# Switch stage of a mixed attention and expert kernel: rows carry the raw token, and finished tiles go to memory by indirect writes

## The edit

Sorted rows grow from 128 to 132 floats: the raw token, its rstd, its shift (minus mean times rstd), its weighted share and its token number. ScalarE normalises each sorted tile when it is used. The up matmul is turned round: VectorE copies the 128x512 up weights of the tile's expert to a fixed place, TensorE multiplies them as four stationary blocks, the hidden tile comes out transposed, and the four transposes and their copy go; gelu runs as four 128x128 pieces that add the bias themselves. VectorE takes the xT copy over from ScalarE, and adds the bias, the share and the raw token. GpSimd writes each finished tile by one indirect DMA to its token rows in memory (a ring of 4 buffers). The sorted store, the 32 gathers and the 32 adds to X are gone; WholeAttention loads each group of X from memory, and is unrolled on TensorE, ScalarE, VectorE and GpSimd, without TensorE's small gate matmuls.

```diff
 class WholeAttention:
-        run_groups(pe, prologue, body, lambda: None)
+        run_unrolled(prologue, body, lambda: None)
     (the same for ScalarE and VectorE; GpSimd's Fori becomes a Python loop; pe_gate calls removed)
         def normalise(n):
+            if n < GROUPS:
+                dve.wait_ge(s[f"got{n}"], past[f"got{n}"] + 16)
     def sync(self, sp):
+        def bring(g):
+            at = slice(g * TPG, (g + 1) * TPG)
+            sp.dma_start(k.X[:, at, :], k.x_dram[:, at, :]).then_inc(s[f"got{g}"], 16)
+
+        bring(0)
+        bring(1)
         for g in range(GROUPS):
             load(g, g % 2)
+            if g + 2 < GROUPS:
+                bring(g + 2)
 class Switch:
     def tensor(self, pe):
-        def up(j, e):
-            at_least(pe, s["biased"], j - 1, past["biased"])
-            pe.matmul(k.bank[2 + j % 2][:, :], self.at(f"xT{j % 2}"), up_w[:, bass.ds(e * F1, F1)],
-                      start=True, stop=True).then_inc(s["up"], 1)
-        def turn_hidden(j):
-            for f in range(F1 // P):
-                last = pe.transpose(k.bank[4 + j % 2][:, f * P:(f + 1) * P],
-                                    self.at(f"hid{j % 2}")[:, f * P:(f + 1) * P], ident)
+        def up(j):
+            pe.wait_ge(s["fetched"], past["fetched"] + j + 1)
+            at_least(pe, s["hid"], j - 1, past["hid"])
+            for f in range(F1 // P):
+                last = pe.matmul(k.bank[2 + j % 2][:, f * P:(f + 1) * P], self.at(f"up{j % 2}")[:, f * P:(f + 1) * P],
+                                 self.at(f"xT{j % 2}"), start=True, stop=True)
+            last.then_inc(s["up"], 1)
     def scalar(self, act):
+        def normalise(j):
+            at_least(act, s["xTp"], j - 1, past["xTp"])
+            act.activation(self.at(f"sx{j % 2}"), self.sorted(j, "x"), ACT.Identity, bias=self.sorted(j, "shift"),
+                           scale=self.sorted(j, "rstd")).then_inc(s["sxn"], 1)
+        def gelu(j, e):
+            act.wait_ge(s["up"], past["up"] + j + 1)
             at_least(act, s["y"], j - 1, past["y"])
+            for f in range(F1 // P):
+                at = slice(f * P, (f + 1) * P)
+                last = act.activation(self.at(f"hid{j % 2}")[:, at], k.bank[2 + j % 2][:, at], ACT.Gelu_apprx_tanh,
+                                      bias=self.at("b1")[:, bass.ds(e * (F1 // P) + f, 1)])
     def vector(self, dve):
+        def turned(j):
+            dve.wait_ge(s["xTp"], past["xTp"] + j + 1)
+            dve.tensor_copy(self.at(f"xT{j % 2}"), k.bank[j % 2][:, 0:P]).then_inc(s["xT"], 1)
+        def fetch(j):
             e = dve.value_load(self.owner(j), min_val=0, max_val=E1 - 1)
+            at_least(dve, s["up"], j - 1, past["up"])
+            dve.tensor_copy(self.at(f"up{j % 2}"), k.arena_b[:, bass.ds(e * F1, F1)]).then_inc(s["fetched"], 1)
             return e
         def keep(j, e):
             dve.wait_ge(s["y"], past["y"] + j + 1)
+            dve.tensor_tensor(self.at(f"pre{j % 2}")[:, 0:D], k.bank[6 + j % 2][:, 0:P], self.at("b2")[:, bass.ds(e * D, D)],
+                              ALU.add)
+            dve.drain()
+            i = j % self.RING
+            if j >= self.RING:
+                dve.wait_ge(s[f"f1_back{i}"], past[f"f1_back{i}"] + 16 * (j // self.RING))
+            dve.scalar_tensor_tensor(out=self.at(f"result{i}"), in0=self.at(f"pre{j % 2}")[:, 0:D],
+                                     scalar=self.sorted(j, "share"), in1=self.sorted(j, "x"), op0=ALU.mult, op1=ALU.add)\
+                .then_inc(s["Y"], 1)
         for j in range(SLOT_TILES + 2):
             if j < SLOT_TILES:
-                owner[j] = bias(j)
+                owner[j] = fetch(j)
+                turned(j)
             if j >= 2:
                 keep(j - 2, owner[j - 2])
-        for t in range(TILES):
-            add(t)
     def gpsimd(self, pool):
+            pool.tensor_copy(self.rows()[:, at, 0:D], k.X[:, at, :]).then_inc(s["f1_raw"], 1)
         for t in range(TILES):
             (scatter of row t to sorted_dram, as before, now 132 floats wide)
-        pool.wait_ge(s["stored"], past["stored"] + 16 * len(self.chunks()))
-        for t in range(TILES):
-            pool.indirect_dma_start(self.rows(t), None, k.results_dram, bass.IndirectOffsetOnAxis(slot[:, t:t + 1], 0))\
-                .then_inc(s[f"back{t // 8}"], 16)
+        for j in range(SLOT_TILES):
+            i = j % self.RING
+            pool.wait_ge(s["Y"], past["Y"] + j + 1)
+            pool.indirect_dma_start(k.x_rows, bass.IndirectOffsetOnAxis(self.sorted(j, "id").bitcast(I32), 0),
+                                    self.at(f"result{i}"), None, bounds_check=B * S - 1, oob_is_err=False)\
+                .then_inc(s[f"f1_back{i}"], 16)
     def sync(self, sp):
-        for a, b in self.chunks():
-            sp.wait_ge(s["Y"], past["Y"] + b)
-            sp.dma_start(k.results_dram[a * P:b * P, :].rearrange("(j p) d -> p j d", p=P),
-                         self.at("sorted")[:, a * D:b * D].rearrange("p (j d) -> p j d", d=D)).then_inc(s["stored"], 16)
```

More of the change, by code:

```diff
@@ L647, in __init__ @@
                                  "pT", "PT", "out", "X")} | {n: 8 * GROUPS for n in ("ctx0", "ctx1", "values0",
-                                                                                  "values1")})
+                                                                                  "values1")}
+            | {f"got{g}": 16 for g in range(GROUPS)})
     def tensor(self, pe):
@@ L680, in back @@
             at_least(pe, s["PT"], g, past["PT"])
-            pe_gate(pe, k)
             for c in range(TPG):
@@ L741, in body @@
                 exp(g + 1, 1 - gp)
-        run_groups(act, prologue, body, lambda: None)
+        run_unrolled(prologue, body, lambda: None)
     def vector(self, dve):
@@ L794, in body @@
             add(g, gp)
-        run_groups(dve, prologue, body, lambda: None)
+        run_unrolled(prologue, body, lambda: None)
     def gpsimd(self, pool):
         k, s, past = self.k, self.s, self.past
-        layer_rstd(pool, k, 0, s, past)
-        with pool.Fori(1, GROUPS + 1) as g:
+        for g in range(GROUPS + 1):
             layer_rstd(pool, k, g, s, past)
@@ L1196 @@
 class Switch:
-    CHUNK = 10
+    CHUNK, RING = 10, 4
     def __init__(self, k):
@@ L1211, in __init__ @@
              "chosen": 1, "counts": 1, "kept": 1, "places": 1, "slots": 1, "owner": 1, "sent": 16 * TILES,
-             "xT": n, "xTp": n, "up": n, "biased": n, "hid": n, "pT": n, "hidT": n, "y": n, "Y": n,
-             "tables": 32, "stored": 16 * len(self.chunks())}
-            | {f"sorted{i}": 16 for i in range(len(self.chunks()))} | {f"back{i}": 8 * 16 for i in range(4)})
+             "sxn": n, "xT": n, "xTp": n, "up": n, "fetched": n, "hid": n, "y": n, "Y": n, "f1_rows": 1,
+             "f1_raw": GROUPS, "tables": 48}
+            | {f"sorted{i}": 16 for i in range(len(self.chunks()))}
+            | {f"f1_back{i}": 16 * len(range(i, n, self.RING)) for i in range(self.RING)})
         self.gate = ATT_W(k.att_w, "switch")
@@ L1230, in tensor @@
         ident = CONST(k.const, "ident")
-        up_w, down_w = k.arena_b[:, 0:E1 * F1], k.arena_b[:, E1 * F1:2 * E1 * F1]
+        down_w = k.arena_b[:, E1 * F1:2 * E1 * F1]
         def turn_tokens(n):
@@ L1236, in turn_tokens @@
             for c in range(TPG):
-                last = pe.transpose(k.bank[n % 2][:, c * P:(c + 1) * P], self.rows(n * TPG + c), ident)
+                last = pe.transpose(k.bank[n % 2][:, c * P:(c + 1) * P], k.xn[:, c, :], ident)
             last.then_inc(s["lnT"], 1)
@@ L1250, in places @@
             mark = self.at("mark")
-            pe.wait_ge(s["tables"], past["tables"] + 32)
+            pe.wait_ge(s["tables"], past["tables"] + 48)
             pe.wait_ge(s["chosen"], past["chosen"] + 1)
@@ L1267, in turn, with down @@
         def turn(j):
-            i = j // self.CHUNK
-            if j % self.CHUNK == 0:
-                pe.wait_ge(s[f"sorted{i}"], past[f"sorted{i}"] + 16)
+            pe.wait_ge(s["sxn"], past["sxn"] + j + 1)
             at_least(pe, s["xT"], j - 1, past["xT"])
-            pe.transpose(k.bank[j % 2][:, 0:P], self.sorted(j), ident).then_inc(s["xTp"], 1)
-        def up(j, e):
+            pe.transpose(k.bank[j % 2][:, 0:P], self.at(f"sx{j % 2}"), ident).then_inc(s["xTp"], 1)
+        def up(j):
             pe.wait_ge(s["xT"], past["xT"] + j + 1)
-            at_least(pe, s["biased"], j - 1, past["biased"])
-            pe.matmul(k.bank[2 + j % 2][:, :], self.at(f"xT{j % 2}"), up_w[:, bass.ds(e * F1, F1)],
-                      start=True, stop=True).then_inc(s["up"], 1)
-        def turn_hidden(j):
-            pe.wait_ge(s["hid"], past["hid"] + j + 1)
-            at_least(pe, s["hidT"], j - 1, past["hidT"])
-            for f in range(F1 // P):
-                last = pe.transpose(k.bank[4 + j % 2][:, f * P:(f + 1) * P],
```

(119 more changed lines are left out.)

1 line of the change is left out of this document (removed).

## The program it belongs to

```python
x = x + jnp.tanh(g_ffn[1]) * _L1_ffn_ref(_layernorm(x, axis=-1), switch_w, switch_b, w1, b1, w2, b2)
x = x + jnp.tanh(g_xattn[2]) * _L2_xattn_ref(_layernorm(x, axis=-1), ctx_1024, ctx_1024, mask, W1, b1, W2, b2)

def _L1_ffn_ref(x, switch_w, switch_b, w1, b1, w2, b2):      # E, F = 8, 512; D = 128
    t = x.reshape(-1, d)
    route_prob = jax.nn.softmax(t @ switch_w + switch_b, axis=-1)
    route_prob_max, routes = jnp.max(route_prob, axis=-1), jnp.argmax(route_prob, axis=-1)
    for e in range(n_experts):
        y = jax.nn.gelu(t @ w1[e] + b1[e]) @ w2[e] + b2[e]
        out = jnp.where((routes == e)[:, None], y, out)
    return (out * route_prob_max[:, None]).reshape(b, s, d)

def _L2_xattn_ref(q, k, v1, mask, W1, b1, W2, b2):           # one head of width 128
    qk = jnp.einsum('bqd,bkd->bqk', proj(q), proj(k)) * scale + mask
    return jnp.einsum('bqk,bkd->bqd', jax.nn.softmax(qk, axis=-1), v1)
```

## The kernel as it stood

| what | value |
|---|---|
| median of three runs | 2076.48 us |
| the profiled execution | 2079.32 us, span 2077.2 us |
| busy shares of the span | TensorE 79%, VectorE 64%, ScalarE 36%, GpSimd 24% |
| Switch: first VectorE work; first scatter; first sorted tile on TensorE | 961.37; 999.67; 1045.53 us |
| Switch: scatter DMAs on GpSimd, from one to the next | 1.26 us |
| WholeAttention: VectorE from one group to the next | 7.17 us for the group outside the loop, 7.37 to 7.50 us inside it |
| ScalarE, 128x128, read on chip with per-row scale and bias (Mixture part) | 489 ns |
| ScalarE, 128x128 copy out of PSUM (Switch part) | 0.27 us |
| VectorE, copy of 128x512 on chip (Mixture part) | 388 ns |
| VectorE, add of a 128x128 PSUM tile (Switch part) | 0.29 us |
| GpSimd, issue of one indirect write to the output (Mixture part) | 983 ns |

### Its profile

The page is one execution under the profiler, slowest core; times in us unless marked ns, Lnnn a source line. Parts: engine busy times, 40 slices in busy tenths (PEclk is TensorE's granted clock), DMA queues, the critical chain, the costliest instruction groups (busy, mean ns, idle before and its releaser), DMA issues.

```text
span 2077.2 us, 40097 instructions
## 1 busy us (share of the span) xinstructions
PE 1634.8 (79%) x13714; PEld 1204.5 (58%) x13714; DVE 1333.4 (64%) x3503; ACT 741.6 (36%) x1317; POOL 498.3 (24%) x609
## 2 busy tenths in 40 slices
PE   5998688979999997997189076777799710999998
PEld 3666255557888884666067043444466610888887
DVE  4776477767667766887133276777688784566564
ACT  2554144432333323663045041222366300444443
POOL 3231233310000002431500613434343206011111
PEclk9999699989999998997589597878899755999999
DMA  2041000000000000041021220000000002100000
GB/s 99 12 144 61 0 2 2 1 1 1 1 0 0 0 0 21 18 166 61 38 66 38 60 62 1 1 0 0 21 17 7 10 0 83 45 9 8 10 9 8
DMA packets 36963, 56.22 MB, mean 27 GB/s; under 512 B 3382, under 2 KB 28345, under 8 KB 35648
## 3 DMA queue, kind: packets, MB, share of 16 engines
q1 hardware_dynamic: 32032, 44.79, 6.6%
q0 software_dynamic: 4768, 9.25, 1.4%
HBM read 38.36 MB, written 15.99 MB: 26 GB/s over the span
## 4 chain that ended last, share of the span: by engine, by line
PE 57%; DVE 17%; issue 9%; DVEq 6%; POOL 5%; ACT 3%; DMA 2%; POOLq 1%; ACTq 0%; SPq 0%
PE psum L1051 4%; PE psum L221 4%; PE psum L1890 3%; PE psum L209 3%; PE psum L197 3%; PE psum L118 3%; PE psum L1847 2%; PE psum L1846 2%; PE psum L191 2%; PE psum L1848 2%; PE psum L119 2%; PE psum L120 2%; PE psum L248 2%; DVE psum L433 2%; DVEq L432 2%
## 5 line engine op out<-in xcount | busy, mean ns | idle before, releaser
L601 POOL TENSOR_TENSOR rstd<-veps,minus_half 128x4 f32<-128x4 f32 x62 | 62.7, 1011 | 600.6 <-DVE veps L594 295.9
L431 DVE TENSOR_REDUCE top<-psum 128x16 f32<-128x1024 f32 x128 | 156.1, 1220 | 53.2 <-PE psum L197 52.9
L555 POOL TENSOR_SCALAR work<-work,const,zero 128x512 f32<-128x512 f32 x240 | 186.7, 794 | 0.0
L364 ACT ACTIVATE work<-psum 128x1024 f32<-128x1024 f32 x128 | 131.3, 1026 | 151.3 <-DVE psum L433 150.4
L357 ACT ACTIVATE work<-psum 128x512 f32<-128x512 f32 x256 | 138.9, 595 | 115.3 <-PE psum L209 114.9
L433 DVE TENSOR_TENSOR psum<-psum,top 128x1024 f32<-128x1024 f32 x128 | 157.8, 1233 | 9.9 <-issue 0.4
L221 PEld LDWEIGHTS psum<-Vblk,work 128*64 128x64 f32 x4096 | 130.5, 138 | 41.7 <-issue 22.5
L197 PE MATMUL psum<-work 64*64 64x512 f32 x1024 | 148.0, 651 | 5.1 <-issue 3.2
L221 PE MATMUL psum<-Vblk,work 128*64 128x64 f32 x4096 | 146.6, 225 | 5.4 <-DVE work L445 5.2
L209 PEld LDWEIGHTS psum<-const,work 128*128 128x128 f32 x1024 | 116.1, 143 | 59.5 <-issue 48.9
L1090 ACT ACTIVATE work<-psum 128x512 f32<-128x512 f32 x128 | 75.7, 597 | 195.9 <-PE psum L120 195.0
(11 more groups left out here) (379 smaller groups left out, 3466.3 us busy)
## 6 DMA issues: line engine op xcount, KB each, us to landing
work<-ctx_t_dram SPq DMA_DIRECT2D x32, 256.0 KB, 2.8
arena_b<-f_w_dram SPq DMA_DIRECT2D x2, 2048.0 KB, 11.1
arena_a<-f_w_dram SPq DMA_DIRECT2D x2, 1984.0 KB, 19.6
arena_a<-f_w_dram SPq DMA_DIRECT2D x2, 1536.0 KB, 12.4
mixed_dram<-blank SPq DMA_DIRECT2D x3, 900.0 KB, 10.1
arena_b<-mixed_dram SPq DMA_DIRECT2D x3, 900.0 KB, 7.4
work<-f_b_dram SPq DMA_DIRECT2D x1, 2560.0 KB, 10.7
X<-x_dram SPq DMA_DIRECT2D x1, 2048.0 KB, 12.8
```

Source lines behind the costliest of these rows:

```text
L431: dve.tensor_reduce(top, sc, AX_X, ALU.max)
L555: last = pool.tensor_scalar(k.Kblk[gp][:, :, h, :], src, CONST(k.const, "head")[:, h:h + 1], k.zero[:, 0:1], ALU.mult, ALU.add)
```

## On the chip

Run time went down by 2.3%.

The changed kernel takes 2030.05 us (median of 4 runs, 2028.33 to 2031.71), the kernel before beside it 2077.55 us (4 runs). The ratio is 0.9771 with a 95% interval of 0.9754 to 0.9788: 47.5 us less. The profiled execution of the changed kernel took 2028.33 us, its span is 2026.5 us.

A forecast was written before the change was run, and what follows sets the result against it. TensorE was taken to set the tiles' pitch, with only DMA traffic running at the Switch part's end. The sum was 2076.5 - 41 - 13 - 1 - 1.5 + 2 = 2022 us, between 2008 and 2038.

The forecast's parts named there:

- the way back: End of the Switch part: 49.1 us of gathers and adds were to shrink to about 8 us, so 41 us go.
- the tiles: Switch part's 39 tiles: without transposes the pitch falls from 2.30 to 1.97 us, 39 x 0.33 giving 13 us.
- The remainder of the way back: After the last tile: issue, landing and semaphores of its indirect write, then the first group of X, about 8 us.
- some 1.2 us of semaphores: End of the Switch part: semaphore time on the path of the last tile's indirect write, some 1.2 us.
- 1 us at the end: End of the Switch tile loop: one pipeline step less, about 1 us gained.
- The pitch: Time per Switch tile: TensorE needs 1.86 to 1.9 us, VectorE is close, so 1.97 us was taken.
- the prediction's four terms: VectorE's work per Switch tile: 0.39 + 0.25 + 0.29 + 0.28 us, plus a drain and a register load.
- a gelu piece: ScalarE in each Switch tile: 0.49 us plus four pieces of at most 0.27 us each, below 1.9 us.
- WholeAttention was put at 1 to 2 us less: WholeAttention: VectorE's work and a GpSimd wait pace it; unrolling returns only the loop's 0.2 us a group, 1 to 2 us.
- The costs of wider rows, a late last normalise and extra GpSimd copies: Added costs: wider rows, a last normalise waiting for the single xn buffer, and extra GpSimd copies, about 2 us together.
- The strongest way to end slower: Switch tiles: small gaps lower TensorE's clock, 1.9 us of matmul takes 3.8, about 2092 us; given little, slower overall 0.02.

## Afterwards

### Why the prediction was right, and what it mis-sized

The prediction said 2022 us within 2008 to 2038; the changed kernel takes 2030.05 us. Direction and main cause were right, the gain was put at 54.5 us and is 47.5 us. Two terms of the sum were too large in the same direction: the way back by 3.7 us and the tiles by 4.5 us. The others came out within 0.2 us of the forecast.

**The main cause, as forecast, is that the way back at the end of the Switch part is gone.** Before the change nothing but the store of the last results, 32 gathers of 1.25 us each and 32 adds ran in the 49.2 us between the last tile and the next part. Afterwards each tile's results leave by an indirect write while later tiles compute, and 11.9 us are left: 37.3 us less, of 46.6 us by the stretches and 47.5 us by the medians. With the store, the gathers and the adds alone left out of the kernel before, and the old tiles and loops kept, the time fell from 2076.43 to 2029.98 us, and the next part began 0.14 us after the last tile. Hardly anything had been hidden in the gap: the next part grew by 0.8 us.

**The remainder of the way back was put at about 8 us; it is 11.9 us.** The step that failed is "some 1.2 us of semaphores" between the landing of the last write and the load of X, a term for which the prediction names no row. The write's landing (2.3 us) and the load (2.8 us) came as forecast, but GpSimd's drain in between took 5.87 us. With a memset in place of this drain, 6.2 us were left of the 11.9 us and the kernel took 2025.29 us; the drain of the next part then took 6.93 us in place of 1.11 us, hidden under VectorE's work. So the cost fell on whichever drain came first after the indirect writes, and it counted only where nothing covered it.

The trace before showed this size. The first two lines are its last gather and last adds, over at 1183.6 and 1187.4 us, and yet the part ended with GpSimd's drain at 1188.91 us; the third is the drain at the end of the program, behind 32 indirect scatters and the 37 indirect writes of the output, for which GpSimd also waits first (ns, then start us):

```profile
1182.66 0.94 POOL L1508 DMA_INDIRECT work<-results_dram,work  x1 [0.30 <-issue]
1185.18 2.19 DVE L1468 SCALAR_TENSOR_TENSOR X<-work,X 128x128 f32<-128x128 f32 x8 [7.85 <-DMA work<-results_dram,work]
```
```profile
L2310 POOLq DRAIN  x1: 5697/5697/5697, 2070.7 to 2070.7; - x1
```

That drain takes 5.70 us, the seven drains of parts without indirect DMAs 0.98 to 1.15 us. The prediction counted the microseconds behind the last gather as gathers. The Trainium skill, "DMA: Bandwidth & Descriptors", section "Anatomy of one DMA", gives a DMA issued by GpSimd a fixed cost of about 2.0 us, most of it the write's receipt; the 2.1 to 2.3 us measured here from issue to landing agree.

**The tiles were put at 13 us plus 1 us at the end; they gave 9.5 us.** TensorE's own work per tile came out as forecast, 1.89 us, but two terms were off:
- The pitch, from one tile to the next, was taken as 1.97 us on the ground that each engine's sum stays below TensorE's 1.86 to 1.9 us. It is 2.03 us. The sums do stay below (VectorE 1.76 us with its register load, where the prediction's four terms added up to 1.21 us); what counts is a ring over two tiles: down matmul, two adds, register load, two copies, up matmul, down matmul, 4.02 us. Moving VectorE's register load out of the ring gave 1.99 us, taking TensorE's register load away as well gave 1.893 us. 36 tiles at 0.276 us less, where 0.33 us for 39 was forecast, are 9.9 in place of 12.9 us.
- The start of the loop was left out. ScalarE loads the gelu's table (1.28 us) once in this part. Before, that was over by 1048.3 us, under the first up matmul, and the first gelu began at 1049.44 us:

```profile
1047.02 1.28 ACT L1348 ACT_TABLE_LOAD   x1
...
1049.44 0.63 ACT L1348 ACTIVATE work<-work 128x512 f32<-128x512 f32 x1 [1.14 <-DVE work L1455]
```

Now ScalarE waits 1.78 us for the first up matmul and loads then, as its timeline shows:

```profile
1044.05 1.07 ACT L1351 ACTIVATE work<-work 128x128 f32<-128x128 f32 x2 [0.31 <-issue]
1046.90 1.28 ACT L1359 ACT_TABLE_LOAD   x1 [1.78 <-PE psum L1286]
1048.20 1.14 ACT L1359 ACTIVATE work<-psum,work 128x128 f32<-128x128 f32 x4
```

From the first up matmul to the third took 4.52 us before and takes 6.12 us now: 1.6 us lost. That the table load is the cause is read from these rows; no run took it away. The end of the loop (up matmul of the 39th tile to the last add) gave 1.1 us back, as forecast. Together: 9.9 - 1.6 + 1.1 = 9.4 of the 9.5 us.

One size was wrong without an effect: a gelu piece was put at 0.27 us at most, by a copy of the same shape. It takes 0.37 us on average, but four in a row overlap and take 1.14 us, near the 1.08 us forecast for them. The piece differs from the copy in its function and in a bias read from on-chip memory; no run separates the two. The Trainium skill, "ScalarE: Activation LUTs", section "What ACT_TABLE_LOAD costs", gives 280 ns + 0.833 ns per element for an instruction whose bias is read so, by which an estimate for a 128-wide piece is 387 ns; the 368 ns of this trace (a mean of 156) lie near it. The same section gives about 1283 ns for a table load, and the 1.28 us here agree.

**WholeAttention was put at 1 to 2 us less; its stretch is 1.6 us shorter.** With the unrolling alone added to the kernel before, the stretch shrank by 1.3 us (66.43 to 65.11 us), while the whole kernel took 2077.44 beside 2076.43 us: a gain of 1 to 2 us is too small to be seen in whole runs. The loads of X from memory cost nothing behind the first group; most groups take 7.12 to 7.16 us with them or without.

**The costs of wider rows, a late last normalise and extra GpSimd copies, put at about 2 us, came out as 1.8 us:** 0.6 us in the front, where the last normalise waits 1.28 us for the single buffer of normalised rows, and 1.2 us between the first scatter and the first up matmul, with wider rows and a normalise of 0.55 us ahead of the first transpose.

**The strongest way to end slower did not come.** It was that small gaps in every tile make TensorE's clock fall to its lower level, for about 2092 us. TensorE's granted clock over the tile loop is 0.97 of full speed, and 1.00 between 1050.9 and 1124.0 us. Only the first two up matmuls, behind TensorE's long wait for the sorted rows, ran at 0.50, the 1.2 GHz level: 1.91 us each, where later ones take 1.06 us. The gaps of 0.1 to 0.2 us a tile never brought it down to the 1.2 GHz level.

What stays open is why GpSimd's drain is long behind indirect DMAs, how far it grows with their number, and which part of TensorE's register work delays the transposes.

### What to carry to other kernels

When an engine waits for a gather of results in token order before anything else can go on, let each finished tile write itself to its rows, and let the next stage load from there: here 49 us of exposed way back became 12 us. In a tile loop that is tuned to one engine, don't stop at the engines' sums; follow one result through every engine's own order of work until it returns to where it started, over as many tiles as that takes, and count register loads and first-use table loads in it. If an engine has waited for its DMAs' semaphores already, ask what its drain at a stage boundary is still for, and put it where other engines' work covers it: leaving it out here only moved its time into the engine's next drain.

### What the runs showed of the hardware

- GpSimd's drain took 5.87 us where it had issued 32 indirect scatters and 39 indirect writes and had waited for all of them; a one-column memset in its place started 0.07 us after the wait and took 0.11 us. The next drain, 60 us later, then took 6.93 us in place of 1.11 us. In the kernel without the way back the drain behind the 32 scatters alone took 2.68 us; parts without indirect DMAs have drains of 0.98 to 1.15 us.
- In VectorE's tile loop a register load whose value the next instruction needs cost 0.41 us of standing; moved ahead of a wait for TensorE, its gap was gone.
- A stall of TensorE of 0.1 to 0.2 us cost 0.1 us more than its own length. From the first pass of an up matmul to the first of the down matmul behind it are 0.89 us without a stall and 0.99 us after one, and the eight passes take 1.06 and 1.16 us. Without a stall the first weight load starts 0.11 us ahead of the first pass, under the matmul before it; after one the two start together. That this is the reason was not tested.

```profile
1056.86 0.97 PEld L1286 LDWEIGHTS psum<-work 128*128 128x128 f32 x8
1056.97 1.06 PE L1286 MATMUL psum<-work 128*128 128x128 f32 x8
...
1059.00 0.97 PEld L1286 LDWEIGHTS psum<-work 128*128 128x128 f32 x8
1059.00 1.16 PE L1286 MATMUL psum<-work 128*128 128x128 f32 x8
```
